# Selector products over 32 rows in pairs, and the output bias on VectorE, in three many-head attention layers

**Profiler page.** The page is one execution under the profiler, slowest core; times in us unless marked ns, Lnnn a source line. Parts: engine busy times, 40 slices in busy tenths (PEclk is TensorE's granted clock), DMA queues, the critical chain, the costliest instruction groups (busy, mean ns, idle before and its releaser), DMA issues. The chain is left out here.

```text
span 1965.0 us, 47525 instructions
## 1 busy us (share of the span) xinstructions
PE 1564.3 (80%) x17091; PEld 1013.5 (52%) x17098; DVE 1476.6 (75%) x3615; ACT 1191.9 (61%) x2318; POOL 148.8 (8%) x164
## 2 busy tenths in 40 slices
PE   6779999999999755078999899973199569999465
PEld 4546666666665532035666466653088436665233
DVE  6778777787787668877777689966299676666678
ACT  4565555555555538847777587752089556665376
POOL 0000000000000000000000000006656400000000
PEclk9879999999999868589999899985599889999755
DMA  7249600000000200000012000001122310000000
GB/s 281 50 99 200 95 0 0 0 0 0 0 0 0 76 6 1 0 7 17 13 30 71 1 3 3 2 2 44 60 65 78 106 44 12 7 12 2 1 12 32
DMA packets 74972, 70.26 MB, mean 36 GB/s; under 512 B 8672, under 2 KB 65890, under 8 KB 74411
## 3 DMA queue, kind: packets, MB, share of 16 engines
q1 hardware_dynamic: 70063, 57.47, 12.0%
q0 software_dynamic: 4544, 8.47, 1.3%
q10 hardware_dynamic: 192, 1.98, 0.2%
HBM read 40.16 MB, written 28.66 MB: 35 GB/s over the span
## 5 line engine op out<-in xcount | busy, mean ns | idle before, releaser
L917 PE MATMUL banks<-E_XT,arena 128*128 (+1 forms) x1536 | 374.5, 380 | 7.8 <-ACTq L837 7.8
L847 ACT ACTIVATE E_H<-E_h 128x512 f16<-128x512 f32 x256 | 161.3, 630 | 225.0 <-DVE E_h L875 225.0
L875 DVE SCALAR_TENSOR_TENSOR E_h<-banks,E_act_out 128x512 f32<-128x512 f32 x256 | 176.3, 689 | 108.5 <-ACT E_act_out L856 104.4
L937 PEld LDWEIGHTS banks<-arena,E_H 128*128 128x128 f16 x3072 | 186.7, 98 | 76.2 <-DVE E_H L881 30.8
L937 PE MATMUL banks<-arena,E_H 128*128 128x128 f16 x3072 | 213.4, 219 | 8.3 <-DVE E_H L881 8.3
L917 PEld LDWEIGHTS banks<-E_XT,arena 128*128 128x128 f16 x1536 | 140.0, 98 | 130.3 <-ACTq L837 7.9
L1978 DVE TENSOR_REDUCE X_neg_max<-banks 128x8 f32<-128x960 f32 x128 | 148.0, 1157 | 45.9 <-PE banks L2159 45.6
L881 DVE SCALAR_TENSOR_TENSOR E_H<-E_h,E_H 128x512 f16<-128x512 f32 x256 | 174.4, 681 | 0.0
L856 ACT ACTIVATE E_act_out<-banks 128x512 f32<-128x512 f32 x256 | 148.4, 580 | 0.0
L1885 ACT ACTIVATE X_PT<-banks 120x1024 f32<-120x1024 f32 x64 | 65.6, 1025 | 56.1 <-PE banks L2178 56.0
L1631 PE MATMUL banks<-wide,G_WT_down 128*128 128x512 f32 x48 | 23.6, 633 | 80.2 <-DVE wide L1586 80.2
(11 more groups left out here) (412 smaller groups left out, 3566.0 us busy)
## 6 DMA issues: line engine op xcount, KB each, us to landing
by_expert<-wide SPq DMA_DIRECT2D x1, 16770.0 KB, 95.5
E_xt<-by_expert SPq DMA_DIRECT2D x39, 130.0 KB, 2.2
wide<-results SPq DMA_DIRECT2D x8, 512.0 KB, 4.8
L_ctxT<-in_ctxT SPq DMA_DIRECT2D x16, 240.0 KB, 3.1
X_ctxT<-in_ctxT SPq DMA_DIRECT2D x16, 240.0 KB, 2.6
X<-in_x SPq DMA_DIRECT2D x4, 512.0 KB, 4.8
arena<-in_L_ffn_w_gate SPq DMA_DIRECT2D x8, 256.0 KB, 3.6
arena<-in_L_ffn_w_up SPq DMA_DIRECT2D x8, 256.0 KB, 4.0
```

The source lines that it names most:

```text
L847: nc.scalar.activation(H[:, u % 2, 0, :], h[:, u % 2, :], ACT.Copy, scale=H_UP).then_inc(h_high.sem, 1)
L875: nc.vector.scalar_tensor_tensor(out=h[:, t % 2, :], in0=c.bank[2 + t % 2][:, :], scalar=1 / (X_UP * W_UP), in1=act_out[:, t % 2, :], op0= ...
L917: last = nc.tensor.matmul(bank[:, :], W[:, e, w_part, at:at + 128], XT[:, x_part, bass.ds(turn.i * TOK, TOK)], start=(k == 0), stop=(k == 2))
L937: last = nc.tensor.matmul(c.bank[6 + e % 2][:, b * D:(b + 1) * D], H[:, u % 2, h_part, b * S:(b + 1) * S], W[:, e % E, w_part, D_COLS + f ...
```

**Old kernel.**

- median of 3 runs: 1972.7 us
- the profiled execution's own time: 1966.78 us
- its span: 1965.0 us
- TensorE matmul busy: 1564.3 us (80%)
- VectorE busy: 1476.6 us (75%)
- ScalarE busy: 1191.9 us (61%)
- mean granted TensorE clock: 0.886

**Reference program.**

```python
# attention of L2 and L3 (queries x, keys and values from a context of 120 rows), 16 heads of 8
Q = proj(query, Wq, bq); K = proj(key_value, Wk, bk); V = proj(key_value, Wv, bv)
scores = jnp.einsum('bhqd,bhkd->bhqk', Q, K) / scale            # scale sqrt(8) in L2, 1 in L3
scores = jnp.where(m, jnp.float32(-1000000000.0), scores)       # L2: mask by key; L3: -1e5, by query and key
attn = jax.nn.softmax(scores, axis=-1)
ctx = jnp.einsum('bhqk,bhkd->bhqd', attn, V)
out = jnp.einsum('bsd,ed->bse', ctx, Wo) + bo                   # added to x
...
# self attention at the head of layer 2's feed-forward part, 16 heads of 8, no mask
h = x + attention(layer_norm(x, ln1_w, ln1_b), w_qkv, b_qkv, w_o, b_o)
```

**Change tried.** Each selector product takes only the 32 rows of `halves` that hold its group's channels; the head numbering is turned for that (group g holds heads 4g to 4g+3, and the value and output indices follow), and the selector matrices, once laid out by one load, have their blocks rearranged by 16 further small loads. Two groups form a pair, written to the two banks in turn, and stand behind the L2178 products of a step and ahead of L2197. The other items stand in other steps. In X2 and X3 the product with `bo_parts` goes, and VectorE adds the bias to the rows of X in even steps; F2 keeps its product.

```diff
@@ later_loads
+    at, width = SMALL["spread"]
+    part = lambda ap: ap.rearrange("d (w g j x) -> d w g j x", w=4, g=GROUPS, j=GROUPS)
+    for g in range(GROUPS):
+        rows = slice(32 * g, 32 * g + 32)
+        for w in range(4):
+            eng.dma_start(part(c.w("spread"))[rows, w, g, :, :], part(c.ins["small"][:, at:at + width])[rows, w, :, g, :]
+                          ).then_inc(c.spread_in, 16)
@@ many_heads
-        if own:
-            LEAD = (None, None, None, Q[0], Q[2], K[0], K[2], K[3])
-            TRAIL = (X_T, QUERIES, KEYS_, VALUES, Q[1], Q[3], K[1], None)
-        else:
-            LEAD = (None, None, K[0], K[1], K[2], K[3], Q[2], None)
-            TRAIL = (KEYS_, X_T, QUERIES, VALUES, Q[0], Q[1], Q[3], None)
+        MADE = ((QUERIES,), (KEYS_,), (Q[0], Q[1]), (Q[2], Q[3]), (VALUES,), (K[0], K[1]), (K[2], K[3]), ())
+        LEAD = (X_T, None, None, Q[1], Q[3], None, K[1], K[3])
+        TRAIL = (QUERIES, KEYS_, Q[0], Q[2], VALUES, K[0], K[2], None)
+        IN_SIDE, IN_PROJ = [X_T, KEYS_, Q[0], Q[2], K[0], K[2]], [QUERIES, Q[1], Q[3], VALUES, K[1], K[3]]
@@ VectorE
+            def add_bias(slot, b):
+                Xb = c.X[:, slot.turn * QUAD + b, :]
+                nc.vector.tensor_tensor(Xb, Xb, c.w(n + "_bo"), ALU.add).then_inc(biased.sem, 1)
...
-                        nc.vector.tensor_tensor(out[:, b % 2, half * HALF:(half + 1) * HALF, :], by_head[:, :, 0:DH],
-                                                rcp[:, u % 2, :].unsqueeze(2).broadcast_to([S, HALF, DH]), ALU.mult
-                                                ).then_inc(out_made.sem, 1)
+                        nc.vector.tensor_tensor(
+                            out[:, b % 2, :, :].rearrange("q (g j) d -> q j g d", g=GROUPS)[:, 2 * half:2 * half + 2, :, :],
+                            by_head[:, :, 0:DH].rearrange("q (i g) d -> q i g d", g=GROUPS),
+                            rcp[:, u % 2, :].rearrange("q (i g) -> q i g", g=GROUPS).unsqueeze(3).broadcast_to([S, 2, GROUPS, DH]),
+                            ALU.mult).then_inc(out_made.sem, 1)
...
+                        if not own:
+                            dve.wait_ge(biased.sem, slot.at(biased, done))
...
+                    if slot.attend and not own and t % 2 == 0:
+                        add_bias(slot, t // 2)
...
-            if not own:
-                output_bias()
@@ TensorE
+            def spread_made(slot, items):
+                k = 0 if items[0] in Q else 1
+                width = QUAD * NK if k else TOK
+                for item in items:
+                    bank_free(slot, item)
+                pe.wait_ge(low_made.sem, low_made.at(slot.s, nth_whole(KEYS_ if k else QUERIES, slot)))
...
+                for half in range(2):
+                    for item in items:
+                        g = item[1]
+                        rows = slice(32 * g, 32 * g + 32)
+                        last = nc.tensor.matmul(place_of(item, slot)[:, 0:width], spread[rows, 2 * k + half, g, :],
+                                                halves[rows, k, half, 0:width], start=(half == 0), stop=(half == 1))
+                        if half == 1:
+                            last.then_inc(projected.sem, 1)
...
-                    for half in range(2):
-                        last = nc.tensor.matmul(dst[:, 0:width], spread[:, 2 * k + half, g, :], halves[:, k, half, 0:width],
-                                                start=(half == 0), stop=(half == 1))
...
-                        nc.tensor.matmul(RESULT, outT[:, b % 2, :], c.w(n + "_wo"), start=True, stop=False)
-                        if slot.s == 1 and b == 0:
-                            pe.wait_ge(bo_made, 1)
-                        nc.tensor.matmul(RESULT, c.ones16[0:3, :], bo_parts[:, :], start=False, stop=True
-                                         ).then_inc(o_done.sem, 1)
-                    if slot.lead(t):
-                        item_made(slot, slot.lead(t))
+                        if own:
+                            nc.tensor.matmul(RESULT, outT[:, b % 2, :], c.w(n + "_wo"), start=True, stop=False)
+                            if slot.s == 1 and b == 0:
+                                pe.wait_ge(bo_made, 1)
+                            last = nc.tensor.matmul(RESULT, c.ones16[0:3, :], bo_parts[:, :], start=False, stop=True)
+                        else:
+                            last = nc.tensor.matmul(RESULT, outT[:, b % 2, :], c.w(n + "_wo"), start=True, stop=True)
+                        last.then_inc(o_done.sem, 1)
+                    if slot.project and t == 0:
+                        item_made(slot, X_T)
...
+                    if slot.project and len(MADE[t]) == 2:
+                        spread_made(slot, MADE[t])
...
-                                                        V[:, slot.place(u), b, GROUPS * slot.rows(u, i)[0] + g, :],
+                                                        V[:, slot.place(u), b, GROUPS * g + slot.rows(u, i)[0], :],
...
-                    if slot.trail(t):
-                        item_made(slot, slot.trail(t))
+                    if slot.project and len(MADE[t]) == 1:
+                        item_made(slot, MADE[t][0])
```

More of the change, by code:

```diff
@@ L108, in __init__ @@
         self.results = nc.dram_tensor("results", (2 * B * S, D), F32).ap()
+        self.spread_in = ctx.enter_context(nc.semaphore("spread_in"))
         self.rest_in = ctx.enter_context(nc.semaphore("rest_in"))
@@ L1696, in many_heads @@
         Q, K = [("Q", g) for g in range(GROUPS)], [("K", g) for g in range(GROUPS)]
-        if own:
-            LEAD = (None, None, None, Q[0], Q[2], K[0], K[2], K[3])
-            TRAIL = (X_T, QUERIES, KEYS_, VALUES, Q[1], Q[3], K[1], None)
-        else:
-            LEAD = (None, None, K[0], K[1], K[2], K[3], Q[2], None)
-            TRAIL = (KEYS_, X_T, QUERIES, VALUES, Q[0], Q[1], Q[3], None)
-        ORDER = [item for pair in zip(LEAD, TRAIL) for item in pair if item]
+        MADE = ((QUERIES,), (KEYS_,), (Q[0], Q[1]), (Q[2], Q[3]), (VALUES,), (K[0], K[1]), (K[2], K[3]), ())
+        LEAD = (X_T, None, None, Q[1], Q[3], None, K[1], K[3])
+        TRAIL = (QUERIES, KEYS_, Q[0], Q[2], VALUES, K[0], K[2], None)
+        IN_SIDE, IN_PROJ = [X_T, KEYS_, Q[0], Q[2], K[0], K[2]], [QUERIES, Q[1], Q[3], VALUES, K[1], K[3]]
+        ORDER = [X_T] + [item for items in MADE for item in items]
         NTH = {item: k for k, item in enumerate(ORDER)}
@@ L1708, in many_heads @@
         NTH_WHOLE = {item: k for k, item in enumerate(WHOLE_ORDER)}
-        IN_SIDE, IN_PROJ = [item for item in LEAD if item], [item for item in TRAIL if item]
         ITEMS = len(ORDER)
@@ L1735, in many_heads @@
         added = Tally(sem("added"), QUAD, 1)
+        biased = Tally(sem("biased"), QUAD)
         block = ctx.enter_context(nc.Block())
@@ L2053, in _, with bank_free @@
                 pe.sem_inc(t.sem, t.credit)
+            def bank_free(slot, item):
+                bank = IN_SIDE if item in IN_SIDE else IN_PROJ
+                if slot is not FIRST:
+                    if bank.index(item):
+                        pe.wait_ge(*taken(bank[bank.index(item) - 1], slot.s))
+                    elif slot.s > 1:
+                        pe.wait_ge(*taken(bank[-1], slot.s - 1))
+                    else:
+                        pe.wait_ge(qk_made.sem, qk_made.at(0, 2 * GROUPS - 1))
+            def spread_made(slot, items):
[4 more added lines that the diff above has]
+                pe.wait_ge(low_made.sem, low_made.at(slot.s, nth_whole(KEYS_ if k else QUERIES, slot)))
+                if slot is FIRST and k == 1:
+                    pe.wait_ge(c.spread_in, 16 * 4 * GROUPS)
+                if slot is FIRST and Q[1] in items:
+                    pe.wait_ge(v_made.sem, v_made.at(0, 0))
+                for half in range(2):
[6 more added lines that the diff above has]
+                            last.then_inc(projected.sem, 1)
             def item_made(slot, item):
                 s, dst = slot.s, place_of(item, slot)
[L2057 to L2062, removed]
+                bank_free(slot, item)
                 if item == X_T:
@@ L2075, in item_made @@
                     last = nc.tensor.matmul(dst[:, 0:width], c.w(n + w), src[:, :], start=True, stop=True)
-                elif item == VALUES:
+                else:
                     for b in range(QUAD):
@@ L2208, in _ @@
             keep_warm(c, PROJ, 8)
-            for item in FIRST_ORDER:
+            for item in (X_T, KEYS_, QUERIES, VALUES):
                 item_made(FIRST, item)
+            spread_made(FIRST, K)
+            for pair in (Q[0:2], Q[2:4]):
+                spread_made(FIRST, pair)
             slots(run)
```

**After the run.** The edit hardly moved the run time (+0.41%).

The kernel takes 1978.01 us (median of 8 runs, 1974.44 to 1987.75), against 1971.72 us before (median of 8, 1967.01 to 1973.04): ratio 1.0041, interval 1.0028 to 1.0055 (the ratios in this document are estimated from all runs; the two medians alone give 1.0032). By the medians it is slower by 6.3 us, where 26 us less were forecast.

A forecast was written before the change was run, and what follows sets the result against it. TensorE was taken to set the pace in X2 and X3, with F2 near its VectorE bound. Savings of 13 (X3), 8 (X2), 2 (F2) and 3 us (first projections, set-up) took 26 off 1972.7: 1947 us, 1936 to 1962 in 8 of 10 cases.

The forecast's parts named there:

- 23 us less forecast: Seven turns of each many-head layer: 13 us off in X3, 8 in X2 and 2 in F2.
- 3 us less forecast: First projections of each many-head layer, and shorter set-up without bias parts in X2 and X3: 3 us off.
- Paired 32-row products overlap, 1.6 us a turn: Selector products on TensorE: row pieces run side by side, a pair of groups falling from about 1.0 to 0.6 us.
- The bias is worth 0.25 us a turn on TensorE, and VectorE's addition may take from it: Four 128-column bias products worth 0.25 us a turn; in X2 VectorE gets four additions, at most 0.28 us each.
- X3 gains 1.85 us a turn, X2 1.2, F2 a little: Seven turns a layer: X3 13 us off, X2 8 us, F2 2 us, being near its VectorE bound.
- the wait for both banks: F2's pairs also wait for ScalarE to empty both banks, a reason given for its gain of only 2 us.
- The strongest way to a slower time: Pairs do not overlap, each waits some 0.5 us for ScalarE's copies of both banks: 1985 us; slower by over 0.2%: 0.05.

**Why the prediction was wrong.**

The forecast was 26 us less; the kernel became 6.3 us slower. Of the 32.3 us between them, 16.6 stand in seven undisturbed turns of each layer (23 us less forecast, 6.4 measured) and 15.7 outside them (3 us less forecast, 12.7 more measured).

**The main cause is where the change puts the work, and the forecast had no price for it.** With the order and the places of the projections changed alone (full rows, bias on TensorE) the kernel took 2025.3 us, 55 us over the kernel before, measured beside it. Its undisturbed turns, same matmuls and full clock, were longer by 1.59 us in X2, 2.80 in F2 and 1.29 in X3, which is 39.8 us over seven turns of each. The places gather the work in F2. The transposes and the wide product for the queries now both stand in step 0, the pair's four products stand in one step, and a pair waits for the readers of two banks. VectorE then has nothing to do until ScalarE has written the high half, and the maximum of step 1 stands behind the low part (kernel after, timeline of VectorE, with the wait and its releaser in brackets):

```profile
1231.75 0.19 DVE L2003 TENSOR_TENSOR F_neg_parts<-F_neg_max,F_neg_parts 128x32 bf16<-128x32 f32 x1
1232.79 0.75 DVE L1953 SCALAR_TENSOR_TENSOR F_halves<-banks,small,F_halves 128x512 f16<-128x512 f32 x1 [0.84 <-ACT F_halves L1865]
...
1234.02 1.22 DVE L1994 TENSOR_REDUCE F_neg_max<-banks 128x8 f32<-128x1024 f32 x1
```

That step is 3.80 us where it was 2.64. It is not a single wait, though: with that low part behind the maximum the step fell to 3.17 us, the next grew by 0.66, and the turn stayed at 24.70.

The lengths of F2's eight steps, from one row maximum to the next, show where its 2.80 us stand:

| step | 0 | 1 | 2 | 3 | 4 | 5 | 6 | 7 |
|---|---|---|---|---|---|---|---|---|
| before | 2.64 | 3.45 | 3.10 | 3.53 | 2.47 | 2.93 | 2.82 | 2.67 |
| new places alone | 3.80 | 3.33 | 2.94 | 3.42 | 3.35 | 3.04 | 3.86 | 2.67 |
| after | 3.80 | 3.33 | 2.51 | 3.10 | 3.32 | 2.92 | 3.02 | 2.67 |

Steps 0, 4 and 6 grew, by 1.16, 0.88 and 1.04 us. The cheap pairs shorten steps 2, 3, 5 and 6, where they stand; steps 0 and 4, which got the product for the queries and the values instead, keep their 2.0 us, and with them F2 loses. In step 4 VectorE has work without a gap, with the copy of the values (0.69 us) now in it. Which single move costs what was not tried.

What TensorE waits for adds to it. Before, an item stood at the end of seven of the eight steps, between the product with the values and the transpose of its output, and so covered ScalarE's copy of that output; only in the last step TensorE waited for it. The pairs stand ahead of the product with the values, and the wait is open in more steps (before, then three lines of the kernel after, all F2):

```profile
1210.79 0.44 PE L2113 MATMUL banks<-small,F_OT 128*128 128x128 f32 x2 [0.90 <-ACT F_OT L1890]
...
1240.26 0.61 PE L2095 MATMUL banks<-F_halves,small 32*128 32x512 f16 x4 [0.32 <-ACT F_QS L1869]
1241.95 0.44 PE L2149 MATMUL banks<-small,F_OT 128*128 128x128 f32 x2 [0.50 <-ACT F_OT L1897]
...
1249.48 0.61 PE L2095 MATMUL banks<-F_halves,small 32*128 32x512 f16 x4 [0.49 <-ACT F_KS L1869]
```

Before, F2's turn has two waits of TensorE of 0.2 us or more, 1.10 us in all. After it has seven, 3.04 us: three for that copy (1.32 us), two of pairs for a bank (0.81), one for the low part (0.51) and one for the negative maximum (0.40). The kernel with the new places alone has the same seven, to 0.01 us. In X3 all four such waits of the kernel after are for the copy, 1.55 us instead of 0.88. More idle time is 2.9 us of the 5.7 that the three turns grew by with the new places alone (0.7, 1.8 and 0.4); the other 2.8 stand in time counted as busy, with the same matmuls, and their cause stays open.

**"Paired 32-row products overlap, 1.6 us a turn": right.** Four products of 512 columns take 0.52 to 0.54 us from the first start to the next matmul's, where over all rows they take 0.95 to 0.97; I had said 0.6 for 1.0 us. Putting pairs of 32 rows into the new places took 1.69 us (X2), 1.74 (F2) and 2.14 (X3) off a turn, 39.0 us in all. The places had cost 39.8. At the start of a layer all four groups of keys stand side by side, and eight products of 480 columns take 0.58 us instead of 1.79, 3.1 times less. The Trainium skill, in TensorE: Matmul & The Clock Gate, section Measured speedup vs the span model, gives 3.07 times for four row tiles of 32; the trace agrees.

**"The bias is worth 0.25 us a turn on TensorE, and VectorE's addition may take from it": too small.** From the pairs with the bias on TensorE to the full change X2's turn fell by 0.40 and X3's by 0.62 us, and the time by 13.4 us (1991.4 to 1978.0), 6.3 of it outside the undisturbed turns. VectorE's addition takes 284 ns and fits into its idle time.

**"X3 gains 1.85 us a turn, X2 1.2, F2 a little": the first was near, the others not.** It came to 1.47, 0.50, and 1.06 lost. The sum over seven turns is 6.4 us less, not 23. The step that failed is the one from "TensorE has less to do" to "the turn is shorter by it": the forecast put the new order of the items at nothing, and it measured 39.8 us. The pairs and the bias, 37 us by the forecast's own terms before it took some off for X2 and F2, gave 46.1 and so 6.4 more than the places took. I had named the wait for both banks and given F2 2 us of gain all the same.

**The clock was left out.** If the turns gained 6.4 us and the kernel lost 6.3, 12.7 us were lost outside the undisturbed turns (times are medians, turns are from one profile). There the profile shows TensorE at 1.2 GHz: at the start of X2 from 882 to 906 us instead of 892 to 898, with a first turn of 31.05 us for 25.48, and in F2 29.43 for 25.91. At the start of X2 TensorE's key and query products took 0.58 and 0.66 us instead of 1.79 and 2.14, and it waited 1.48, 0.76 and 1.70 us around them (before 1.30, 1.13 and 0.79): 3.94 us idle instead of 3.22, around 1.2 us of work instead of 3.9. But short products are not the whole of it: with full rows in the new places X2's first turn was longer still (34.26 us with the bias on VectorE, 35.85 with it on TensorE), and with 32 rows in the old places 34.96. Inside a turn of F2 the clock fell like this (busy times and clock, one line a stretch):

```profile
1182.00:1183.00 1.00, 0.60 (x5) 0.33 (x4) 0.86 (x5) 0.69 (x1) 0.00 (x0) 1.00 0.00 0
1183.00:1184.00 1.00, 0.67 (x25) 0.47 (x24) 1.00 (x4) 0.67 (x3) 0.00 (x0) 1.00 0.00 0
1184.00:1185.00 1.00, 0.82 (x16) 0.40 (x20) 0.96 (x4) 0.80 (x1) 0.00 (x0) 1.00 0.00 0
1185.00:1186.00 1.00, 1.00 (x20) 0.61 (x9) 0.86 (x3) 0.58 (x2) 0.00 (x0) 0.94 0.06 16
...
1187.00:1196.00 9.00, 8.50 (x95) 5.77 (x86) 5.72 (x16) 4.65 (x9) 0.00 (x0) 0.50 0.01 2
```

Before the fall TensorE was busy 60, 67 and 82% of three stretches, which hold its waits of 0.40 and 0.51 us for the negative maximum and the low part; that turn took 28.28 us for 24.67. Other turns with the same waits kept the full clock. With full rows in the new places, and also with the 32-row pairs and the bias on TensorE, the clock fell in no later turn of X2 or F2 of the one profile each; in all three profiles with the 32-row pairs and the bias on VectorE it did. Why was not found. The 12.7 us are thus partly the clock's, but how much was not settled: idle products put into the waits at the layers' starts shortened the low stretch there from 27 to 17 us and moved it, and the time stayed (1982.8 us against 1978.0, intervals overlapping). The two causes add: 39.8 us in the turns by the places, 12.7 us outside them. With the new places alone 15 us were lost outside the undisturbed turns as well.

**The strongest way to a slower time named the wrong failure.** It had the products not overlap, at 1985 us. They did overlap. The other half of it, waits of some 0.5 us of each pair for both banks, came true in part: 0.32 and 0.49 us for two of F2's four pairs, 0.23 us for one of X2's, and none of 0.2 us or more in X3. Nor does its sum give 1985 us: four waits of 0.5 us over 21 turns are 42 us, and without the overlap 6.5 us of the forecast's savings are left, which makes 2008.

**What to carry to other kernels.**

Price a move of work by itself, even when it comes with a cheaper instruction: in a software pipeline whose engines are 64 to 97% busy, new places for the same matmuls cost 0.04 to 0.12 of a turn here (30.87 for 29.58 us, 26.41 for 23.61), as much as the cheaper products gave back. Before work is moved, ask which wait it covers where it stands: here it was ScalarE's copy of the output, 0.26 to 0.56 us each time it was left open. Read undisturbed turns and granted clock separately, since a turn can get shorter while the clock takes it back.

**What the runs showed of the hardware.**

- A product over 32 rows, alone, is as fast as one over 128, but what follows it over all rows starts later: of two products in the same 32 rows, 512 columns, the second started 0.227 us behind the first, as with 128 rows, and the next matmul, over all rows, 0.305 us behind the second instead of 0.216. With 32 rows alone, in the old places, the kernel took 2000.4 us. The Trainium skill, TensorE: Matmul & The Clock Gate, section Why this matters for your kernels, says a single product over 32 rows takes the same time as one over 128; the trace agrees, and the 0.09 us come on top of it.
- With 32 rows alone TensorE stayed at 1.2 GHz at the start of X2 from 883 to 927 us, with a busy share of 96 to 100% from 890 to 920 us; before, at 90%, it was back at full clock after 7 us. With full rows in the new places (bias on VectorE) it stayed low too, from 899 to 923 us, 92 to 95% busy from 900 to 920. A high busy share in the profile did not bring the clock back by itself; what does was not found.
- Four products of two row groups, two to each bank, 512 columns each, took 0.52 to 0.54 us from the first start to the next matmul's; four over all rows in the same places took 0.95 to 0.97 us.
